# Cross-attention kernel: group 0's first layer-1 K/V projection moved behind the first transposed scores, into another PSUM bank

### What does this kernel compute?

```python
# layer 0
qh, kh, vh = heads(x @ Wq.T + bq), heads(ctx @ Wk.T + bk), heads(ctx @ Wv.T + bv)
attn = where(mask == 0, -1e9, qh kh^T / sqrt(8))
x = layernorm(softmax(attn) vh @ Wo.T + bo + x) * gamma + beta
# layer 1
q = heads(rmsnorm(x, gamma_q) @ Wq1.T)
k, v = heads(rmsnorm(ctx, gamma_kv) @ Wk1.T), heads(rmsnorm(ctx, gamma_kv) @ Wv1.T)
w = where(abs(pos - idx) <= 1, square(relu(q k^T / sqrt(8))), 0)
out = x + (w / max(w.sum(-1), 1e-6)) v @ Wo1.T
```

### Which lines change?

`project_kv(0, 0)` moves from step -1 to step 0, behind the scores of that step, and writes the bank `ps_tok` instead of `ps_l`; it waits for the second `kf` product, the last reader of that bank, and no longer for the max rows' copy. Its copy on ScalarE moves from step -1, ahead of the first exponential, to step 1, behind the second. Its middle term moves from step 1 to step 2, behind the copy of the second half. The small product for the constant row `c0`, which also uses `ps_tok`, moves from step 1 to step 2 behind that copy, and VectorE's reading of it from step 2 to step 3. The second max rows no longer wait for the first K/V copy. GpSimd's program stays as it is.

```diff
--- before.py
+++ after.py
@@ -210,7 +210,7 @@
 
         def kv_bank(g, half):
             if g == 0:
-                return (ps_l, ps_s)[half]
+                return (ps_tok, ps_s)[half]
             return (ps_prep, ps_l if g > 1 else ps_tok)[half]
 
         def kv_term(g, half, t):
@@ -692,7 +692,7 @@
                 elif j >= 4 and j % 2 == 0:
                     pe.wait_ge(kvf_ok, j + 1)
                 elif j >= 1:
-                    pe.wait_ge(kvf_ok, 1 if j < 3 else j + 1)
+                    need(pe, kvf_ok, j + 1 if j >= 3 else 0)
                     need(pe, prodv_ok, GROUP * (j // 2 - 2))
                 bank = max_row_bank(j)
                 for i in range(2):
@@ -740,7 +740,7 @@
 
             def project_kv(g, half):
                 if g == 0 and half == 0:
-                    pe.wait_ge(m_ok, 1)
+                    pe.wait_ge(k_f, 2)
                 elif half == 0:
                     pe.wait_ge(v_ok, g + 1)
                 elif g == 1:
@@ -941,10 +941,12 @@
                     keep_busy(n)
                 if n == -2:
                     project_v(0, -1)
-                if n == -1:
+                if n == 0:
                     project_kv(0, 0)
                 if n == 1:
                     project_kv(0, 1)
+                if n == 2:
+                    pe.wait_ge(kvf_ok, 1)
                     pe.wait_ge(bv_ok, 1)
                     nc.tensor.matmul(ps_tok[:, 0:P], bv_rep[:, :], woT, start=True, stop=True).then_inc(c0_ps, 1)
 
@@ -1148,7 +1150,7 @@
                     copy_kv(1, u - 5)
                 if (u == 3 or u == 4) and is_group(G + 1) and G >= 1:
                     copy_kv(G + 1, u - 3)
-                if u == 1 and is_group(G):
+                if u == 1 and is_group(G) and G >= 1:
                     middle_kv(G, 0)
                 if (u == 0 and is_group(G - 1)) or (u == 4 and is_group(G)):
                     copy_pv(2 * G - 1 if u == 0 else 2 * G)
@@ -1178,10 +1180,11 @@
                     square(0, range(GROUP))
                 if n == -2:
                     copy_v(0)
-                if n == -1:
+                if n == 1:
                     copy_kv(0, 0)
                 if n == 2:
                     copy_kv(0, 1)
+                    middle_kv(0, 0)
 
             def copy_pv(j):
                 act.wait_ge(pv_ps, j + 1)
@@ -1338,7 +1341,7 @@
                 if n == -3:
                     dve.wait_ge(idx_ld_in, 16)
                     nc.vector.tensor_scalar(idx32[:, :], idx_ld[:, :], -2.0, 130.0, ALU.max, ALU.min).then_inc(idx32_ok, 1)
-                if n == 2:
+                if n == 3:
                     dve.wait_ge(c0_ps, 1)
                     dve.wait_ge(rows_loaded, 16)
                     nc.vector.tensor_tensor(c0[:, :], ps_tok[:, 0:P], rows_bc[:, 0, :], ALU.add).then_inc(c0_ok, 1)
```

### What does the profiler show before the change?

How to read it: one execution, slowest core, us unless ns; L and a number is a source line. 1 busy time by engine, 2 the same in 40 slices (tenths; PEclk the granted TensorE clock), 3 DMA queues, 4 the chain that set the end, 5 groups by cost and what they waited for, 6 DMA issues and landing times.

```text
span 250.2 us, 8269 instructions
## 1 busy us (share of the span) xinstructions
PE 206.3 (82%) x3220; PEld 164.8 (66%) x3220; DVE 196.7 (79%) x334; ACT 178.4 (71%) x386; POOL 185.6 (74%) x263
## 2 busy tenths in 40 slices
PE   3813978799689997999799979997889789999673
PEld 1211747577566985688668866786768677889562
DVE  7789665547666997889788988989778977788982
ACT  3442679979896889669876987698758869586501
POOL 5998258147847976997599949994897489687672
PEclk9965599999959999999999999999999999999999
DMA  5499655434642544236522742363020010301003
GB/s 190 124 271 220 171 133 173 135 102 117 184 148 66 163 113 148 67 106 197 137 71 80 210 128 66 93 165 94 4 57 13 22 48 6 108 4 46 0 0 86
DMA packets 32741, 26.68 MB, mean 107 GB/s; under 512 B 3146, under 2 KB 30522, under 8 KB 32702
## 3 DMA queue, kind: packets, MB, share of 16 engines
q1 hardware_dynamic: 31110, 24.82, 36.2%
q10 hardware_dynamic: 1592, 1.32, 2.6%
HBM read 11.09 MB, written 2.12 MB: 53 GB/s over the span
## 4 chain that ended last, share of the span: by engine, by line
POOL 36%; PE 16%; issue 15%; DVE 14%; ACT 7%; SPq 5%; DMA 4%; ACTq 1%; POOLq 0%; DVEq 0%
DVE negm L1292 6%; POOL kv L546 4%; POOL kvf L542 3%; SPq L320 3%; POOL o L593 3%; POOL xb L553 3%; POOL onehot L611 3%; DVE prod L1330 2%; POOL tg L537 2%; POOL x L606 2%; POOL crs L521 2%; POOL tg L603 2%; DMA xres<-in_x_dram 2%; DMA kst<-k 2%; ACT probs L1107 2%
## 5 line engine op out<-in xcount | busy, mean ns | idle before, releaser
L1292 DVE TENSOR_REDUCE negm<-ps_a 128x8 f32<-128x1024 f32 x60 | 73.1, 1218 | 22.0 <-PE ps_a L683 22.0
L1107 ACT ACTIVATE probs<-ps_b 128x1024 f32<-128x1024 f32 x64 | 64.9, 1015 | 11.3 <-PE ps_b L661 10.8
L683 PE MATMUL ps_a<-kst,qst 62*128 62x128 bf16 x480 | 24.9, 225 | 8.0 <-DMA kst<-k 6.0
L661 PE MATMUL ps_b<-qst,kst 64*128 64x128 bf16 x512 | 26.1, 223 | 4.2 <-ACT probs L1107 3.9
L661 PEld LDWEIGHTS ps_b<-qst,kst 64*128 64x128 bf16 x512 | 15.0, 96 | 13.3 <-issue 4.3
L838 PE MATMUL ps_l<-kv,onehot 128*128 128x128 bf16 x288 | 21.4, 219 | 2.6 <-DVE vpad L1319 2.1
L683 PEld LDWEIGHTS ps_a<-kst,qst 62*128 62x128 bf16 x480 | 16.9, 99 | 10.1 <-issue 6.8
L838 PEld LDWEIGHTS ps_l<-kv,onehot 128*128 128x128 bf16 x288 | 17.7, 98 | 5.0 <-DVE vpad L1319 2.4
L542 POOL TENSOR_TENSOR kvf<-kvf,kv 128x512 f32<-128x512 f32 x16 | 18.5, 1159 | 1.8 <-ACT kvf L1093 1.8
L546 POOL TENSOR_TENSOR kv<-kvf,kv 128x512 bf16<-128x512 f32 x16 | 18.3, 1160 | 2.0 <-ACT kv L1098 2.0
L593 POOL TENSOR_TENSOR o<-prod 128x256 f32<-128x256 f32 x14 | 10.3, 739 | 11.5 <-DVE prod L1330 11.5
(11 more groups left out here) (202 smaller groups left out, 584.7 us busy)
## 6 DMA issues: line engine op xcount, KB each, us to landing
qst<-q SPq DMA_DIRECT2D x48, 128.0 KB, 2.5
kst<-k SPq DMA_DIRECT2D x38, 128.0 KB
xT<-in_xT_dram SPq DMA_DIRECT2D x8, 256.0 KB, 3.5
cT<-in_ctxT_dram SPq DMA_DIRECT2D x8, 256.0 KB, 2.8
cg<-in_ctx_dram SPq DMA_DIRECT2D x8, 256.0 KB, 4.4
xres<-in_x_dram SPq DMA_DIRECT2D x8, 256.0 KB, 4.6
out_dram<-outg SPq DMA_DIRECT2D x7, 256.0 KB, 3.1
kst<-k ACTq DMA_DIRECT2D x10, 128.0 KB
```

What stands on the lines that cost most here:

```text
L661: last = nc.tensor.matmul(ps_b[:, 512 * e + (t % 4) * P:512 * e + (t % 4 + 1) * P], kst[p][rows, t, at:at + S], qst[p][rows, t, at:at + S] ...
L683: last = nc.tensor.matmul(bank[:, 512 * e + (t % 4) * P:512 * e + (t % 4 + 1) * P], qst[p][rows, t, at:at + S], kst[p][rows, t, at:at + S] ...
L1107: act.activation(probs[b % 3][:, 1024 * c:1024 * (c + 1)], ps_b[:, :], ACT.Exp, scale=SCALE).then_inc(exp_ok, 1)
L1292: nc.vector.tensor_reduce(negm[j % 2][:, b % 2, :, 4 * c:4 * c + 4], max_bank(i)[:, :].rearrange("p (e t k) -> p e t k", e=2, t=4), AX.X, ...
```

### How long did it take before?

| what | value |
|---|---|
| time, median of 3 runs | 252.56 us (252.47 to 253.62) |
| the profiled execution | 252.06 us, span 250.2 us |
| busy: PE, DVE, ACT, POOL | 206.3, 196.7, 178.4, 185.6 us |
| chain that ended last, by engine | POOL 36%, PE 16%, issue 15%, DVE 14% |
| granted TensorE clock, 15 to 31 us | 0.50 |
| granted TensorE clock, 31 to 39 us | 1.00 |
| TensorE at work without a gap | from 24.68 to 32.64 us |

### What was predicted before the run?

It took the order on TensorE and ScalarE, while the pipeline fills, as the bound. A late clock's 1.5 to 2 us, weighed with the case of no slip, summed to +1.1 us: 253.7 us, range 251.4 to 255.6.

### Faster or slower?

The edit cost 0.89% of the run time.

The changed kernel takes 254.96 us (median of 19 runs, 253.34 to 256.77) against 252.47 us of the kernel before (19 runs, 251.74 to 254.66). The ratio is 1.0089, with an interval of 1.0067 to 1.0112: slower by 0.9%, and by 2.5 us between the medians. The profiled execution took 254.27 us against 252.06, with a span of 252.5 us against 250.2. The busy times stayed (TensorE 206.1 us, VectorE 196.1, ScalarE 178.7, GpSimd 185.2), so the loss is waiting and not added work. The ratios in this document leave out executions that took over 1.5% more than the fastest of the same kernel; the medians have all in.

A forecast was written before the change was run, and what follows sets the result against it.

The forecast's parts named there:

- The projection was nearly free at its old place: TensorE ahead of the first transposed scores: they can't start before 29.85 us, so the move leaves TensorE idle 1.3 us or more.
- The first exponential gains 0.9 us, up to 1.6: ScalarE: without the copies that held it from 31.15 to 32.07 us, the first exponential starts 0.9 to 1.6 us earlier.
- The gain is given back: Projection before second transposed scores costs 1.03 us (2.07 half clock); at unchanged clock, third and fourth exponentials within 0.3 us.
- GpSimd's low query term comes about 2 us later: GpSimd waits for the moved copies before group 2's low query term, about 2 us later, mostly with slack behind.
- The clock decides: TensorE's rise to full clock at about 31 us, just after the new gap, somewhat likelier than not slips by some microseconds.
- one of no slip: TensorE's clock rises as before, at about 31 us; third and fourth exponentials stay within 0.3 us of now.
- the case of the slip: TensorE's clock rises late; half rate on this and the next projections costs 1.5 to 2 us at the fourth exponential.
- The outcome on the other side: Clock on time, earlier first exponential carries to the fourth, later waits shrink: 251.2 us; faster by over 0.5% had 0.15.

### Why was the prediction right: the clock, with its price set too low?

The main cause: TensorE went idle for 1.86 us while its clock was still low, just ahead of the moment at which it had risen before. The clock stayed at half rate for 20.5 us instead of 17.1 and rose at about 36.2 us instead of 31.0 (it had also fallen 1.8 us later in this profile, which is no effect of the change). The moved projection, now ahead of the second transposed scores, ran in that half-rate stretch (2.08 us instead of about 1.1). The second exponential started 2.61 us later and 2.3 us of it reached the end. With the idle time filled by fourteen products whose result nobody reads, and all moves of the change left in, the kernel took 252.77 us instead of 254.96 (before: 252.47 and, beside that run, 252.31). With the projection alone put back into its old place it took 252.23 us.

The profiles agree. In three of them TensorE idled for 1.2 to 1.9 us while the clock was still low (the changed kernel, the same with GpSimd's residual moved, and one of two of the kernel before without the projection), and in all three the clock was at half rate for 20.5 us. In the kernel before and in the one without the projection but with the idle time filled it was 17.1 us. In the remaining three it had risen at 28.6 to 29.1 us, ahead of the idle time, and what idle time came behind (0.82 to 1.53 us) made no difference to it.

Point by point:

- The projection was nearly free at its old place, said the prediction, since the first transposed scores can't start before 29.85 us, and TensorE would idle for 1.3 us or more. Right: it idled for 1.86 us. They start at 30.52 us against 30.55; in this execution the transfer of the max rows ended the wait, in another the eighth maximum did, at 30.16.
- The first exponential gains 0.9 us, up to 1.6. Measured 0.90 (32.07 to 31.17 us).
- The gain is given back, and with an unchanged clock the third and fourth exponentials lie within 0.3 us of before, as the copies fill a gap of ScalarE. In an execution of the kernel with the filled idle time, whose clock was full from 28.6 us on, they started at 36.74 and 40.63 us against 37.17 and 40.57; the third gained 0.43 us, a little more than said, though the copies stood ahead of it (from 35.32 us) and left ScalarE no gap. At the same clock, the projection behind the first scores costs 0.5 us at the fourth.
- GpSimd's low query term comes about 2 us later, mostly with slack behind it. It came 5.2 us later, as the late clock held back the copy it waits for; with the idle time filled and a full clock it was 2.7 us (38.07 against 35.40). The slack was real: with GpSimd's residual moved behind it the term came 2.9 us earlier and the kernel still took 255.19 us.
- The clock decides: right in kind. What failed is the size of the loss: the prediction gave 1.5 to 2 us at the fourth exponential, measured 2.61. On TensorE the second transposed scores moved by 1.17 us through the slower work ahead of the projection, and by 2.01 us through the projection, less 0.52 us of idle time that it used up. At full rate the projection holds them for 1.06 us. So the clock's part is 1.17 + 0.95 = 2.12 us and the order's 1.06 - 0.52 = 0.54. The prediction counted the clock's part only, a little low, and took the order as even.
- The chances hardly preferred what came: 0.43 for slower by over 0.5%, 0.42 for within 0.5%. The point, 253.7 us, mixed this case with one of no slip, in which the kernel would have stayed where it was. The measured 254.96 us lies in the range, near the case of the slip. As a forecast of the likeliest case it should have stood there, at 252.56 + 2.1 + 0.5 = 255.2 us.
- The outcome on the other side, an earlier first exponential carried through at full clock (251.2 us), did not come even where the clock was full: with the idle time filled the earlier first exponential (by 1.09 us) was used up at the second (0.07 us behind its start before), and the median was 252.77 us.

Part of the shift is given back on the way. It is 2.69 us at the thirteenth exponential and 2.38 at the seventeenth. Between them the clock falls for a second time, in both kernels. Before it is low from about 68.6 to 75.4 us, and after from about 73.7 to 77.1, half as long. A stretch of both kernels (length, busy of PE, PEld, DVE, ACT, POOL, granted clock, DMA share, GB/s), of the kernel before:

```profile
72.00:74.00 2.00, 1.94 (x21) 1.60 (x21) 0.85 (x1) 2.00 (x7) 1.59 (x2) 0.50 0.55 149
```

The same stretch of the changed kernel:

```profile
72.00:74.00 2.00, 0.92 (x18) 0.78 (x19) 1.64 (x3) 2.00 (x6) 0.27 (x1) 0.93 0.15 46
```

No run was made for this, but a kept profile bears on it. In the changed kernel with GpSimd's residual moved, the clock was low from 73.7 to 80.5 us, twice as long as in the changed kernel, and the shift grew from 2.80 us at the thirteenth exponential to 3.60 at the eighteenth instead of shrinking to 2.38. Whether the moved residual or chance made that stretch the longer one is open.

The Trainium skill, "TensorE: Matmul & The Clock Gate", section "What's actually happening", says that the throttled clock is the default and that activity releases it. The traces agree with both: the first two pairs of products of the kernel before (L719, from 4.40 and 8.63 us) take 2.06 us each and later ones 1.12 (the granted clock of the profile reads 1.00 at these first ones all the same, so their rate is read from their times), and the clock stayed at 0.50 for 20.5 us in the kernel whose TensorE idled 1.86 us, against 17.1. The same page says in "What you observe" that the moment of the transition differs from run to run; it gives half a microsecond to either side. Here the spread is wider: in kernels whose work on TensorE is the same until 28.5 us, the clock rose at 28.6, 29.1 and 31.0 us without an idle time ahead of the rise, and at 34.8, 36.1 and 36.2 us with one.

What stays open is, first, how much of the median the profile explains. The profiled execution of the changed kernel took 254.27 us. In nine of the 19 executions the clock was at half rate for more than 28.5 us in all (25.3 in the profiled one), and their median is 255.5 us; the other ten have 254.1. So about 1.6 us of the 2.5 come without more time at half rate than the kernel before can have (up to 28.1 us), and the rest goes with longer or further stretches at half rate that no profile of this kernel caught. They ended, too, when the idle time was filled or the projection put back: none of those 20 executions was over 28.5 us.

Second, with the first projection taken out of the kernel before, eight of ten executions took 254.6 to 257.4 us, and none of them was caught in a profile. The two that were profiled took 252.2 and 252.3 us, one of them with a late rise that cost only 0.85 us at the fourth exponential. With the idle time filled none of ten was long (251.84 us), but these ran on another chip, on which the kernel without the products was timed only once (252.34 us). That the filling ended the long executions is likely and not shown, and where in them the time goes isn't known.

### What carries over to other kernels?

Before you move matmuls off a place where TensorE would otherwise wait, look at the granted clock behind it. Work that stood in such a wait was nearly free here and kept TensorE at work until its clock rose; moved away, it was paid for itself, and so was the late clock. Where such work has to move, try small products in the idle time (14 here: the median went from 254.96 to 252.77 us), and time enough executions, since one profile shows only one of the possible moments of the rise.

### What did the runs show of the hardware that was not expected?

- Taking work away went with a slower kernel: with 2 us of TensorE work left out, the median was 255.28 us against 252.31 beside it. With 14 small products in its place it was 251.84 us (252.61 beside it, on another chip).
- Idle times of 0.82, 0.87 and 1.53 us just behind the rise left the clock at 1.00. Idle times of 1.19, 1.41 and 1.86 us while it was still low went with 20.5 us at half rate, against 17.1 without one.
- The same work has its stretches at half rate in different places from execution to execution: one of 3.4 us at 49.1 us, in only one of the profiles, put all later exponentials back by 1.0 us.
